# A transformer decoder block on eight cores: the own token tile computed in the third slot, ranks counted in two parts, another order of the steps

**Profile.** One profiled execution on the slowest core, in us unless ns is written; L12 is line 12 of the kernel. 1 busy time (PEld: TensorE's weight loads), 2 busy tenths in 40 slices (PEclk: granted clock), 3 DMA queues, 4 the chain that ended last, 5 costly groups with the idle time before them and its releaser, 6 DMA issues.

```text
span 110.0 us, 3368 instructions; the slowest of 8 cores (108.7 to 110.0 us)
## 1 busy us (share of the span) xinstructions
PE 101.0 (92%) x1376; PEld 78.0 (71%) x1376; DVE 74.3 (68%) x235; ACT 61.7 (56%) x138; POOL 38.5 (35%) x77
## 2 busy tenths in 40 slices
PE   5999997797999999999999979999997879999991
PEld 3788786575768666566666748867875769897990
DVE  5975456754998999989878623176157688198831
ACT  0516754562767778799874687785562329422320
POOL 6972152440482864822440391300011392000000
PEclk9999999999999999999999999999999967999999
DMA  2646456676008974475350000000000000000000
GB/s 58 124 103 181 92 135 155 165 231 162 5 9 237 226 266 145 131 226 156 97 164 0 0 6 0 6 0 6 0 0 0 9 0 0 0 0 0 6 0 24
DMA packets 5267, 8.60 MB, mean 78 GB/s; under 512 B 1121, under 2 KB 3601, under 8 KB 5169
## 3 DMA queue, kind: packets, MB, share of 16 engines
q0 software_dynamic: 1360, 4.48, 13.6%
q1 hardware_dynamic: 3442, 3.56, 12.7%
q10 hardware_dynamic: 450, 0.35, 1.7%
HBM read 7.60 MB, written 0.66 MB: 75 GB/s over the span
## 4 chain that ended last, share of the span: by engine, by line
PE 84%; DVE 7%; issue 4%; ACT 3%; POOL 1%
PE bank L1290 7%; PE bank L1482 7%; PE bank L1065 7%; PE bank L1268 6%; PE bank L1061 6%; PE bank L1491 6%; PE bank L1374 5%; PE bank L1392 4%; PE bank L1245 4%; PE bank L1146 3%; PE bank L1349 3%; PE bank L1200 3%; PE bank L1180 2%; PE bank L1248 2%; PE bank L1154 2%
## 5 line engine op out<-in xcount | busy, mean ns | idle before, releaser
L889 DVE TENSOR_REDUCE nmax<-bank 128x1 f32<-128x384 f32 (+1 forms) x32 | 19.0, 618 | 2.0 <-PE bank L1250 2.0
L702 ACT ACTIVATE prob<-bank 128x512 f32<-128x512 f32 x28 | 16.3, 596 | 3.6 <-PE bank L1268 3.2
L576 POOL TENSOR_TENSOR rstd<-veps,neghalf 128x2 f32<-128x2 f32 (+1 forms) x8 | 5.4, 682 | 19.9 <-DVE veps L827 19.8
L873 DVE TENSOR_REDUCE nmax<-bank 128x4 f32<-128x1024 f32 (+1 forms) x8 | 7.3, 953 | 6.6 <-PE bank L1154 6.6
L750 ACT ACTIVATE prob<-bank 77x512 f32<-77x512 f32 x16 | 8.7, 593 | 3.2 <-PE bank L1378 3.2
L1268 PE MATMUL bank<-Qs,Ks 83*128 83x128 bf16 x112 | 10.5, 220 | 0.0
L571 POOL TENSOR_SCALAR_AFFINE_SELECT prob<-prob 128x512 f32<-128x512 f32 x8 | 5.1, 636 | 15.0 <-ACT prob L702 14.9
L1482 PE MATMUL bank<-xownT,mw_sb 128*128 128x128 f32 x64 | 9.4, 301 | 0.0
L1268 PEld LDWEIGHTS bank<-Qs,Ks 83*128 83x128 bf16 x112 | 7.2, 98 | 2.9 <-issue 0.8
L1290 PE MATMUL bank<-prob,Vs 128*32 128x128 f32 x224 | 9.2, 279 | 0.0
L668 ACT ACTIVATE prob<-bank 128x768 f32<-128x768 f32 x8 | 6.2, 811 | 5.1 <-PE bank L1185 5.1
(11 more groups left out here) (171 smaller groups left out, 229.0 us busy)
## 6 DMA issues: line engine op xcount, KB each, us to landing
mw_sb<-in_mw POOLq DMA_DIRECT2D x8, 512.0 KB, 4.4
Ks<-k_scr SPq DMA_DIRECT2D x4, 288.0 KB
Qs<-q_scr SPq DMA_DIRECT2D x3, 192.0 KB
late_sb<-in_late SPq DMA_DIRECT2D x1, 390.0 KB, 4.9
k_scr<-kparts SPq DMA_DIRECT2D x3, 128.0 KB, 2.7
x_sb<-in_x SPq DMA_DIRECT2D x2, 128.0 KB, 3.1
before_sb<-in_before POOLq DMA_DIRECT2D x1, 256.0 KB, 4.9
q_scr<-qparts SPq DMA_DIRECT2D x3, 64.0 KB, 3.1
```

The costliest lines, as they stand in the source:

```text
L702: act.activation(prob[n % PRB][:, i * S:(i + 1) * S], ps[k][:], ACT.Exp).then_inc(s_exp, 1)
L873: ins = dve.tensor_reduce(nmax0[n % 2][:, lt], four[:, :, cols], AX.X, ALU.max, negate=True)
L889: dve.tensor_reduce(nmax[n - NG][:, i:i + 1], ps[k][:, 0:key_blocks(n) * P], AX.X, ALU.max, negate=True)\
```

**Old kernel.**

| | us |
|---|---|
| median of 3 runs | 116.06 (112.69 to 117.46) |
| the profiled execution, its own time | 111.84 |
| its span, slowest core / all cores | 110.0 / 108.7 to 110.0 |
| TensorE matmul busy | 101.0 (92%), 1376 instructions |
| VectorE, ScalarE, GpSimd busy | 74.3 (68%), 61.7 (56%), 38.5 (35%) |
| TensorE idle from 10 to 30 us / 30 to 80 us / 80 to 105 us | 2.52 / 0.72 / 2.15 |
| share of the chain that ended last | TensorE 84%, VectorE 7%, issue 4%, ScalarE 3% |

**Task.**

```python
x = x + attn(layernorm(x), W_qkv, W_o)                # causal, scores - slopes * rel (ALiBi)
x = x + xattn(layernorm(x), ctx, Wq, bq, Wk, bk, Wv, bv, W1, b1, W2, b2)
x = x + ffn(layernorm(x), gate_w, w1, w2)

def attn(x, W_qkv, W_o):
    q, k, v = heads(x @ W_qkv.T)
    s = where(causal, q @ k.T * hd ** -0.5 - slopes * rel, min)
    return (softmax(s) @ v) @ W_o.T

def xattn(x, y, ...):
    q, k, v = x @ Wq + bq, y @ Wk + bk, y @ Wv + bv
    out = softmax(q @ k.T * hd ** -0.5) @ v
    return relu(out @ W1 + b1) @ W2 + b2

def ffn(x, gate_w, w1, w2):
    probs = softmax(x @ gate_w)                       # 512 tokens x 8 experts
    top_p, top_idx = top_k(probs.T, 128)              # each expert takes its 128 best tokens
    h = gelu(x[top_idx] @ w1)
    return scatter_add(top_idx, (h @ w2) * top_p)
```

**Modification.** The cross-attention, MLP, norm and gate are computed in slots instead of tiles. Slot 2 holds the core's own tile; slots 0, 1 and 3 hold tiles 1, 2 and 3, and where one of these is the own tile, tile 0 takes its place. The slots are filled by matmuls with identities scaled by one or zero, and by scaled additions of the residual on GpSimd. The experts read slot 2 of the third norm's transpose. The ranks are counted over slots 0 to 2 and then over slot 3. The fills of constants on GpSimd and VectorE are steps of the table, one more bank holds expert hiddens (4 instead of 3), and the table is new as a whole. The queries are read back for all heads at once, as before.

```diff
 W0 = W + P
 
 Q_BLOCKS = ((0, 1), (2,), (3,))
+OWN = 2
+SLOT_TILE = {0: 1, 1: 2, 3: 3}
 M_BLOCKS = ((0, 1), (2,), (3,))
-G_BLOCKS = ((0, 1), (2,), (3,))
+P_BLOCKS = ((0, 1, 2), (3,))
+
+
+def known_after(slot):
+    return block_of(Q_BLOCKS, SLOT_TILE.get(slot, NT - 1)) + 1
...
-ls 0, fx, ls 1, p1 0, lx 0, p1 1, wqs, xt 0 0, fill 7 7, lx 1, hr, xc 0 0, xt 1 1, kz1 2, xc 1 1, qproj 0 3, kz 0 2,
-qproj 1 4, q0c 3, kz 1 2, kproj 0 6, qpart 0 4, kproj 1 7, kza 6, qwrite 0, qrest 0 4, mx0 0 0 1 2 3, kpart 0 0 6,
...
-gg 0 7, ms 2 6, x3t 1 5, ow 0 4, x3c 1 5, gg 1 5, gz 0 7, p3 2, gx 0, ow 1 4, mx_ 2,
-gz 1 5, gx 1, x3t 2 5, ow 2 4, gp 0, x3c 2 5, gg 2 5, xoc 4, gz 2 5, gx 2, gp 1, gp 2,
-eh 0, eh 1, eh 2, eo 0, pt, eo 1, rs 0, eh 3, eo 2, eh 4, rs 1, eo 3, eh 5, eo 4, eh 6, eo 5, eh 7, eo 6, eo 7
+fill 7 4, ls 0, p1 0, p1 1, ls 1, pf, xc 0 1, xt 0 1, kz1 5, hw, qproj 0 2, q0c 2, lx 0, kproj 0 7, xt 1 4, wqs,
...
+fill 7 4, ls 0, p1 0, p1 1, ls 1, pf, xc 0 1, xt 0 1, kz1 5, hw, qproj 0 2, q0c 2, lx 0, kproj 0 7, xt 1 4, wqs,
+mx0 0 0 1 2 3, kproj 1 6, dc, owni, kza 7, fx, krest 0 0 7, qproj 1 4, xc 1 4, ca0 0 0, lx 1, krest 1 0 6, ctx 5,
...
+mx0 3 0 1 2 3, nc0 0 6, nt0 2 7, ca0 1 1, pv0 0 5, pv0 1 7, ot 0 6, mr0 2 0 1 2 3, sc0 2 2 3 4 5, max 4 0 7, mw 0,
+vc 0 7, vc 1 5, ex0 0 0 4 5, max 4 1 1, max 4 2 6, np0 2, mr0 3 0 1 2 3, ex0 0 1 6 7, nc0 1 5, max 4 3 0,
+ex0 1 0 4 5, max 5 0 2, nt0 3 3, ot 1 7, max 5 1 1, np0 3, on 0 6, mw 1, sc0 3 3 4 5 6, max 5 2 0, max 5 3 2,
+pv0 2 1, nmt 4 0, max 6 0 4, ex0 1 1 6 7, nc0 2 7, max 6 1 5, mw 2, oc 0 5, mr_ 4 0 7, max 6 2 2, max 6 3 1, oc 1 7,
+mr_ 4 1 1, mr_ 4 2 6, ex0 2 0 2 3, max 7 0 6, pi, ca0 2 0, ex0 2 1 4 5, nc0 3 3, ca0 2 1, nmt 5 3, kwrite 0, pv0 3 0,
+ot 2 4, max 7 1 2, sc 4 0 3, ot 3 5, mr_ 4 3 0, mw 3, sc 4 1 1, ex0 3 0 3 4, ex0 3 1 5 6, max 7 2 7, max 7 3 0,
+max 8 0 6, sc 4 2 3, sc 5 0 4, mr_ 5 0 2, sc 5 1 1, max 8 1 2, mr_ 5 1 1, oc 2 1, nmp 4, kwrite 1, kwrite 2, ont 0 5,
...
+ex 11 2 1, cnt 1 6, res 2 2, kread 1 0, csc 0 5 0 7 3, csc 1 2 4 1 6, cmr 3 0 1 6, x2t 2 5, x2t 3 7, q2 2 5,
+cv 0 1 0, cnp 3 0, cmr 3 1 1 5, ex 11 3 3, cv 0 3 0, mw 5, cmx 2 2 3 4 5, cnp 3 1, cv 1 1 1, oc 10 2, oc 11 1,
...
+mr 1 0 1, kread 0 1, at 1, kread 1 1, mc 2 2, mh 2 1 2, ka 5 5, x3t 0 7, my 2 2, x3t 1 0, p3 0, gg 0 7, eh 0 3,
+eh 1 5, mr 2 0 1, ka 6 0, x3t 2 7, gg 1 0, kb 4 6, ka 7 7, gg 2 6, kb 5 6, eh 2 1, eh 3 4, pt 0 2, kb 6 6, eh 4 7,
+th, ra 0 2, ra 1 6, x3c 0 7, kb 7 6, x3c 1 0, gx 0, x3c 2 7, ra 2 0, gx 1, wt, re 0 1, re 1 1, re 2 1, p3 1, ra 3 3,
+re 3 1, gx 2, ge 0 3, pt 1 5, re 4 0, eo 0 1, ptc 0 2, rb 0 2, eo 1 1, rb 1 6, ge 1 5, ra 4 7, eo 2 1,
+ra 5 5, ge 2 1, ra 6 0, eo 3 1, re 5 0, eh 5 3, ptc 1 5, ge 3 4, ra 7 7, re 6 4, ge 4 7, eh 6 2, eh 7 3,
+re 7 5, eo 4 0, ge 5 3, ge 6 2, eo 5 0, eo 6 4, eo 7 5, ge 7 3, p3 2
 """
...
             def own_tokens():
+
                 pool.memset(prparts[:], 0.0).then_inc(s_prpad, 1)
+                pool.memset(picks_sb[:], 0.0).then_inc(s_pickpad, 1)
                 pool.wait_ge(s_own, 16)
+                pool.tensor_scalar(tie_sb[:], own_sb[:], TIE, None, ALU.mult)
+                link(pool.tensor_scalar(rest_sb[:], own_sb[:], -1.0, 1.0, ALU.mult, ALU.add))
                 for t in range(NT):
-                    ins = pool.tensor_scalar(own_ident[:, t], ident[:], own_sb[:, t:t + 1], None, ALU.mult)
+                    pool.tensor_scalar(own_ident[:, t], ident[:], own_sb[:, t:t + 1], None, ALU.mult)
+                for t in SLOT_TILE.values():
+                    ins = pool.tensor_scalar(rest_ident[:, t], ident[:], rest_sb[:, t:t + 1], None, ALU.mult)
                 ins.then_inc(s_ownident, 1)
...
+            def before_in_slots():
+
+                pool.wait_ge(s_before, 16)
+                for slot, t in SLOT_TILE.items():
+                    pool.tensor_scalar(before_at[:, slot * P:(slot + 1) * P], before_sb[:, t * P:(t + 1) * P],
+                                       rest_sb[:, t:t + 1], tie_sb[:, t:t + 1], ALU.mult, ALU.add)
+                to = before_at[:, OWN * P:(OWN + 1) * P]
+                link(pool.tensor_scalar(to, before_sb[:, 0:P], own_sb[:, 0:1], None, ALU.mult))
+                for t in range(1, NT):
+                    link(pool.tensor_scalar(before_share[:], before_sb[:, t * P:(t + 1) * P], own_sb[:, t:t + 1], None, ALU.mult))
+                    ins = pool.tensor_tensor(to, to, before_share[:], ALU.add)
+                    if t < NT - 1:
+                        link(ins)
+                ins.then_inc(s_beforeat, 1)
+
+            def slot_residual(m):
+
+                if m == OWN:
+                    shares = [(t, own_sb[:, t:t + 1]) for t in range(NT)]
+                else:
+                    t = SLOT_TILE[m]
+                    shares = [(0, own_sb[:, t:t + 1]), (t, rest_sb[:, t:t + 1])]
+                to, onto = x_at[:, m], b2_sb
+                if new(s_late, 48):
+                    pool.wait_ge(s_late, 48)
+                if m:
+                    pool.wait_ge(s_at, m)
+                for i, (t, share) in enumerate(shares):
+                    if new(s_res, block_of(Q_BLOCKS, t) + 1):
+                        pool.wait_ge(s_res, block_of(Q_BLOCKS, t) + 1)
+                    link(pool.tensor_scalar(share_of[:], x_sb[:, t], share, None, ALU.mult))
+                    ins = pool.tensor_tensor(to, onto, share_of[:], ALU.add)
+                    onto = to
+                    if i < len(shares) - 1:
+                        link(ins)
+                ins.then_inc(s_at, 1)
...
-            pool.wait_ge(s_mlpres, len(M_BLOCKS))
-            for t in range(NT):
-                ins = pool.tensor_scalar(x_pick[:, t], x_sb[:, t], own_sb[:, t:t + 1], None, ALU.mult)
-            link(ins)
-            link(pool.tensor_tensor(x_pick[:, 0:2], x_pick[:, 0:2], x_pick[:, 2:4], ALU.add))
-            pool.tensor_tensor(x_own[:], x_pick[:, 0], x_pick[:, 1], ALU.add).then_inc(s_xown, 1)
...
-                if m == len(G_BLOCKS) - 1:
-                    act.activation(first_exp[:], idle[:, 0:1], ACT.Gelu)
-
-            play({"q0c": first_queries, "kza": later_keys, "kpart": key_part, "nc0": first_copy_negmax, "ex0": first_exponents, "xc": copy_xnT, "qpart": query_part, "vc": copy_values, "k2c": copy_context, "nmc": copy_negmax,
-                  "ex": exponents, "oc": copy_oT, "onc": copy_onT, "x2c": copy_xnT2, "q2c": cross_queries,
-                  "cnc": copy_cross_negmax, "cex": cross_exponents, "coc": copy_cross_oT, "mc": copy_conT,
-                  "mr": hidden_mlp, "x3c": copy_xnT3, "xoc": copy_xownT, "gx": gate_exponents})
-            for e in range(E):
-                if e == 2:
-                    if new(s_prTp, 1):
...
+            def rank_known(e, k):
+
+                known = P_BLOCKS[0][-1] + 1
+                dve.wait_ge(s_rankp, e + 1)
+                if e == 0:
+                    dve.wait_ge(s_beforeat, 1)
                 if e >= 2:
                     dve.wait_ge(s_rank, e - 1)
-                dve.scalar_tensor_tensor(ahead[e % 2][:], ps[rank_banks[e % NG]][:], p_own[:, e:e + 1], before_sb[:],
-                                         ALU.subtract, ALU.is_gt, accum_out=rank[:, e:e + 1]).then_inc(s_rank, 1)
-            dve.wait_ge(s_rank, E)
-            link(dve.tensor_scalar(weight[:], rank[:], CAP - 0.5, 1 / RANK_SCALE, ALU.is_lt, ALU.mult))
-            link(dve.tensor_tensor(weight[:], weight[:], p_own[:], ALU.mult))
-            dve.wait_ge(s_xown, 1)
-            for e in range(E):
-                if new(s_y, y_ready[e]):
-                    dve.wait_ge(s_y, y_ready[e])
-                before_it = x_own if e == 0 else result[(e - 1) % 2]
+                dve.scalar_tensor_tensor(ahead[e % 2][:, 0:known * P], ps[k][:, 0:known * P], pr[:, OWN, e:e + 1],
+                                         before_at[:, 0:known * P], ALU.subtract, ALU.is_gt,
+                                         accum_out=rank[0][:, e:e + 1]).then_inc(s_rank, 1)
+
+            def room_left():
+
+                dve.wait_ge(s_rank, E)
+                dve.tensor_scalar(p_own[:], pr[:, OWN], 1 / RANK_SCALE, None, ALU.mult)
+                dve.tensor_scalar(room[:], rank[0][:], -1.0, CAP - 0.5, ALU.mult, ALU.add).then_inc(s_room, 1)
+
+            def rank_last(e, k):
+                t = P_BLOCKS[1][0]
+                dve.wait_ge(s_lastp, e // NG + 1)
+                if e >= 2:
+                    dve.wait_ge(s_last, e - 1)
+                dve.scalar_tensor_tensor(ahead[e % 2][:, t * P:(t + 1) * P], ps[k][:, e % NG * P:(e % NG + 1) * P],
+                                         pr[:, OWN, e:e + 1], before_at[:, t * P:(t + 1) * P], ALU.subtract, ALU.is_gt,
+                                         accum_out=rank[1][:, e:e + 1]).then_inc(s_last, 1)
+
+            def weights():
+                dve.wait_ge(s_last, E)
+                dve.wait_ge(s_room, 1)
+                link(dve.tensor_tensor(weight[:], rank[1][:], room[:], ALU.is_lt))
```

(120 more changed lines are left out.)

223 lines of the change are left out of this document (103 added, 120 removed).

**Predicted.** The prediction took the kernel to be bound by TensorE, counting only its idle and slowed time. Its terms, -1.0 -1.15 -1.2 -0.5 +1.0 = -2.85 us, gave 113.2 us, range 109.3 to 116.9.

**Outcome.** The kernel now needs 3.7% more time.

The kernel became slower: 116.4 us (median; 115.6 to 117.0) against 114.4 for the kernel before, a ratio of 1.037 with a 95% interval of 1.034 to 1.040 (the ratio leaves disturbed executions out, which the medians hold; the quietest of before took 112.7). The forecast was 113.2 us, within 109.3 to 116.9, and faster: the 116.4 lies inside those bounds, but the kernel moved the other way.

What follows compares the result with a forecast made beforehand.

Steps and rivals of the forecast that it cites:

- The step that failed: Around the first attention half, moving later maxima and scores forward into TensorE's 2.52 us of idle time recovers about 1.2 us.
- The rival that was named: Early expert weight loads between the first causal masks delay the key and query read-back; 118.8 us; slower by over 2%: 0.22.
- the other part of the rival: GpSimd's seven identity scalings delay the first mask; part of the 118.8 us case, with both table reloads on the last gate's chain.
- the clock at the end of the kernel: In the last tile's chain before the experts, filling with expert matmuls saves 1.15 us of TensorE's clock loss.
- The eight plus eight rank matmuls: Split ranks stream 8 x 512 columns one after another in 1.76 us, against 0.33 for one strip group; net about 1.0 more.
- The first transpose: At the start, statistics come ahead of fills, but all 37 warm-up matmuls precede the first transpose; gain perhaps 0.5 us.
- two more tables of 1.28 us: A Gelu load ahead of the gates' exponents may make ScalarE load twice more at 1.28 us, mostly beside expert matmuls.
- terms for the end, the first attention half and the ranks: End: 1.0 us idle and 1.15 clock loss saved; first attention half: 1.2 saved; split ranks: 1.0 added.

**Why the prediction was wrong.**

**The main cause.** The new table of steps lets SyncE read the keys of the first heads ahead of the queries. The late maxima need both, and they came late: the first of them started at 31.9 us on the slowest core instead of 25.7, with TensorE idle for 5.5 us right before it. That this is the order of the reads, and not another part of the change, was shown by edits in both directions. Put alone into the kernel before, it moved that start from 25.9 to 30.6 us (mean of the cores) and made the kernel 7.8% slower (ratio 1.078, 1.070 to 1.087). Undone in the changed kernel, it moved the start from 30.0 to 27.4, which is what the 25.9 of before and the 1.5 us of work that now comes first add up to, and the ratio from 1.037 to 1.014. That edit also moved the small read of the rank picks to the end; moved by itself, it left the start at 30.0. A third pair of kernels, both with all of GpSimd's loads late, started at 26.9 us with the queries first and at 30.2 in the changed order (means), and took 1.051 and 1.100 of the time before; both are slow because of another mask that their late table holds up. With the queries first and the weights out of the way of the table of earlier tokens as well, the ratio was 1.000 (0.994 to 1.006), so no slowdown is left beyond that interval.

**How the order does it.** There are two parts, and only one is explained. In the kernel before, DMA carried 168 GB/s from 17 to 20 us, while the last key parts were on their way to DRAM. With the keys' reads first it carried 44: SyncE waited until the keys had landed at 18.4 us and issued the queries from 20.1 us on instead of 16.8. What was not moved in those 3 us, 0.37 MB, would take some 2.4 us at the 142 to 167 GB/s that followed (an estimate), of the 4.7 us that TensorE started later. The rate was lower too, 167 against 224 GB/s from 23 to 26 us. In the changed kernel SyncE did not stand there: it issued its first read of keys at 18.07 us, right behind its last write, and the queries only 0.9 us later than with the queries first. There the lower rate is what is seen: 152 against 183 GB/s from 20 to 25 us in the mean of the cores, and 146 against 187 with GpSimd's loads out of the way. Why this order of reads is served more slowly no run here tells. The Trainium skill's page "DMA: Bandwidth & Descriptors" says under "Queues, rings and completion order" that each engine consumes its descriptors in ring order, which would keep queries behind keys once both are issued; no run here shows that by itself.

**The step that failed.** The forecast took 1.2 us as saved around the first half of the attention, by moving late maxima and scores forward into TensorE's idle time (2.52 us from 10 to 30 us). It took for granted that keys and queries would be there. They had next to nothing to spare before: first use at 25.7 us, reads issued up to 21.4, and DMA busy at 0.77 up to 27. Part of the idle time that was to be filled may have been this wait already, as TensorE was idle for 0.2 to 1.3 us right before that first use on the eight cores. Instead of 1.2 gained, the slowest core lost 4.7 us up to its first late maximum (6.2 later, of which 1.5 is work that now stands ahead of it). In the new table the late maxima come where the read-back was not ready, and the reads themselves had been put in another order, which the forecast did not look at.

**The rival that was named, and its reason.** The forecast's way to slower, 118.8 us, was that expert weights loaded between the first masks delay the read-back. The wait came where it said, its reason did not hold: with the weights alone issued late, at 39 us, the kernel was still at 1.032 (1.029 to 1.035) with 5.0 us of wait, and early weights alone in the kernel before left that at 1.004 (0.996 to 1.013) of its time. The weights do have a part by another path. They stood ahead of the table of earlier tokens, which took 11.2 us to land, and the scaling of that table stood ahead of a mask: with the queries first, TensorE waited 2.1 us for that mask. GpSimd's seven scaled identities, the other part of the rival, ended at 18.4 us, and the first mask began at 19.3 as before.

**The clock.** The wait costs more than its length. Behind it TensorE ran at 0.54 and 0.50 of full clock (1.2 of 2.4 GHz) up to 40 us, and VectorE then set the pace with the maxima. With 36 added matmuls in the wait, on which no result depends, the clock stayed full on seven cores, and all that follows the first late maximum took 79.5 to 80.4 us instead of 81.4 to 83.5. The forecast priced the clock at the end of the kernel, 1.15 us, and not here.

**What the forecast had right.** At the end it came as said: from 80 us to the last result (113 and 108 us) TensorE idled 1.6 us instead of 2.5, and the clock was 1.00 where it had been 0.78. The eight plus eight rank matmuls took 1.74 us (estimated 1.76). The first transpose came 0.6 us later, and the first maxima 0.4 us earlier (estimated 0.5). ScalarE loaded two more tables of 1.28 us. Behind the first late maximum the rest took 83.7 us before and, with the clock held, 80.0 in the mean of seven cores; less the 1.5 of work that only changed sides, that is 2.2 us less. The forecast's terms for the end, the first attention half and the ranks come to 2.35 (1.0, 1.15 and 1.2 saved, 1.0 added). That the sums are near is in part luck: the 1.2 was not measured by itself, and the other engines could run ahead while TensorE waited.

With the queries first and the weights late, 10 of 48 core spans in the executions compared kept the full clock. They took 106.4 us in the mean, where such cores of the kernel before took 109.3. So a gain of about the size forecast is there on cores that are spared the lower clock; the slowest core of an execution, which sets the kernel's time, was never one of them.

One term was read on one core only. The 1.15 us of lower clock near the end were lost on core 7, where 24 expert matmuls took 3.98 us instead of 2.92. Its neighbours kept the full clock there and still had spans up to 109.8 us against its 110.0, so saving that loss alone could shorten the kernel in that execution by 0.2 us. In 16 of 17 other executions of it, the slowest core had a lower mean clock, with 110.8 to 112.2 us, so the term may be worth more there.

**What stays open.** With the queries first TensorE still waits for the read-back, 1.8 us on the slowest core, and 2.1 to 3.0 us on all of them with the weights later. The queries' parts are written last in the changed kernel, from 16.2 us on, and with the queries first SyncE's first read is issued at 19.6 us instead of 16.8; this was seen, and no run undid the order of the writes. Why this order of reads gets a lower rate is open, and so is why the later weights went with a later start (mean 28.6 us against 27.4). GpSimd's table of earlier tokens was then issued at 24.0 us; with that and its other loads late as well, the mean start was 26.9, which makes the table a suspect and no more. Why equal cores differ by 5 us is open too.

**What to carry to other kernels.**

Before work is moved forward, look at when its inputs land, and read from the trace how much they are early; here it was hardly at all, and a table that puts users earlier has to put the transfers earlier too. On an engine that issues its transfers in order, whatever is ready first should stand first: a read that has to wait for a write holds up the issue of all behind it. And order can cost where nothing stands still, as the lower rate here shows, so it is worth a run of its own. And a step on the masks' engine that waits for a load of its own makes that load critical: in this kernel it turned harmless early weights into a wait of TensorE.

**What the runs showed of the hardware.**

Equal cores with equal programs got the same reads 5 us apart: the first late maximum started between 26.9 and 32.0 us. In the kernel before, in which TensorE was idle for at most 1.3 us in front of it, it was 25.1 to 26.1. The time of the kernel is that of the unluckiest core.

The order in which one engine issued the same reads changed the rate at which they moved. With GpSimd's loads out of the way it was 187 GB/s from 20 to 25 us with the queries first (mean of eight cores, 166 to 210) and 146 with the queries behind the first keys (109 to 175).

The read-back kept the 16 DMA engines at 0.70 to 0.77 of their time on the slowest core of the kernel before, 17 to 26 us. The Trainium skill's page "DMA: Bandwidth & Descriptors" says under "Why a DMA increments its semaphore by 16 and not by 1" that such a transfer runs on the largest number of engines up to 16 that divides the slowest dimension of both sides. Here, with 24 and 72 rows, that would be 12 of 16, by my estimate a share of 0.75; the trace agrees.

Behind a wait of 2.3 us TensorE's clock fell too, to 0.60 in the mean from 30 to 35 us, in the run with the queries first and the weights behind the second late mask. In the kernel before, idle for 0.9 us in all from 25 to 30 us, it stayed at 1.00.
